# Nine matmuls on zeros per turn between TensorE's steps in a decoder layer

**Profile.** The page is one execution under the profiler, slowest core; times in us unless marked ns, Lnnn a source line. Parts: engine busy times, 40 slices in busy tenths (PEclk is TensorE's granted clock), DMA queues, the critical chain, the costliest instruction groups (busy, mean ns, idle before and its releaser), DMA issues.

```text
span 971.4 us, 19152 instructions
## 1 busy us (share of the span) xinstructions
PE 887.3 (91%) x6400; PEld 700.8 (72%) x6400; DVE 579.4 (60%) x1376; ACT 423.2 (44%) x833; POOL 350.7 (36%) x512
## 2 busy tenths in 40 slices
PE   2677999999999999999998989999999999999997
PEld 1555666666666676766665568987989889999996
DVE  4256768777787767777666335545544555454554
ACT  1122545555555555555454524434344343444432
POOL 4010114324443244422433414544544333343341
PEclk8557978987789777887767699999999999999999
DMA  7112221122211221212202024333334454444342
GB/s 211 25 49 73 74 67 42 54 65 74 67 43 44 75 75 45 60 49 75 76 2 80 3 78 131 130 130 130 131 130 130 142 170 152 136 149 138 130 130 97
DMA packets 62226, 88.89 MB, mean 92 GB/s; under 512 B 7297, under 2 KB 42321, under 8 KB 62161
## 3 DMA queue, kind: packets, MB, share of 16 engines
q1 hardware_dynamic: 62128, 88.03, 29.6%
q0 software_dynamic: 32, 0.02, 0.0%
HBM read 59.23 MB, written 2.38 MB: 63 GB/s over the span
## 4 chain that ended last, share of the span: by engine, by line
PE 80%; DVE 7%; ACT 6%; issue 4%; DMA 2%; SPq 1%; POOL 0%; DVEq 0%; ACTq 0%; POOLq 0%
PE bank L1070 20%; PE bank L1058 19%; PE bank L916 8%; PE bank L1001 8%; ACT xprobs L536 4%; PE bank L971 3%; PE bank L886 3%; PE bank L930 3%; PE bank L907 2%; PE bank L897 2%; DVE xnegmax L732 2%; PE bank L937 2%; PE bank L977 2%; PE bank L1009 2%; PE bank L978 1%
## 5 line engine op out<-in xcount | busy, mean ns | idle before, releaser
L1070 PE MATMUL bank<-Q,K 128*128 128x256 f32 x1088 | 201.7, 283 | 4.8 <-DVE XQK L830 4.7
L807 DVE SCALAR_TENSOR_TENSOR xprobs<-bank,probs 128x512 f32<-128x512 f32 x136 | 93.8, 690 | 171.9 <-PE bank L1058 160.7
L1070 PEld LDWEIGHTS bank<-Q,K 128*128 128x128 f32 x1088 | 177.6, 191 | 18.5 <-issue 5.3
L536 ACT ACTIVATE xprobs<-bank 128x512 f32<-128x512 f32 x256 | 143.8, 596 | 80.7 <-PE bank L916 76.3
L732 DVE TENSOR_REDUCE xnegmax<-bank 128x2 f32<-128x512 f32 x256 | 167.8, 681 | 16.7 <-PE bank L907 15.8
L586 ACT ACTIVATE K<-xprobs 128x512 fp32r<-128x512 f32 x136 | 86.1, 633 | 204.5 <-DVE xprobs L807 204.4
L1070 PE MATMUL bank<-Q,XQK 128*128 128x256 f32 x544 | 153.9, 283 | 0.0
L1058 PE MATMUL bank<-x_hi,Q 128*128 128x512 f32 x544 | 149.7, 396 | 3.9 <-DVE logits L796 1.1
L916 PE MATMUL bank<-XQK 32*128 32x256 f32 x512 | 119.1, 382 | 14.6 <-ACT xprobs L536 12.7
L464 POOL CAST Q<-w_sb 128x256 fp32r<-128x256 f32 x136 | 54.6, 402 | 211.8 <-PE bank L1070 206.3
L916 PEld LDWEIGHTS bank<-XQK 32*128 32x128 f32 x512 | 81.2, 233 | 52.5 <-ACT xprobs L536 31.6
(11 more groups left out here) (127 smaller groups left out, 1116.3 us busy)
## 6 DMA issues: line engine op xcount, KB each, us to landing
probs<-gates_dram SPq DMA_DIRECT2D x68, 512.0 KB, 3.7
w_sb<-experts SPq DMA_DIRECT2D x68, 256.0 KB, 2.7
XQK<-xqk_parts SPq DMA_DIRECT2D x48, 256.0 KB, 2.5
K<-qk_hi SPq DMA_DIRECT2D x32, 128.0 KB, 3.6
Q<-qk_hi SPq DMA_DIRECT2D x64, 64.0 KB, 3.4
ctx<-ctx_in SPq DMA_DIRECT2D x16, 128.0 KB, 2.1
K<-qk_lo SPq DMA_DIRECT2D x16, 128.0 KB, 3.3
Q<-qk_lo SPq DMA_DIRECT2D x32, 64.0 KB, 2.7
```

The costliest lines, as they stand in the source:

```text
L536: nc.scalar.activation(xprobs[:, :, n, :], exp_ring[slot][:].rearrange("p (k t) -> p k t", k=NX), ACT.Exp, scale=XSCALE).then_inc(x2c_done, 1)
L807: nc.vector.scalar_tensor_tensor(out=act1[u], in0=bank[4 + u][:], scalar=0.0, in1=groot[side][:, blk, :], op0=ALU.max, op1=ALU.mult).then_ ...
L1070: mm = pe.matmul(bank[tile // 2][:, (tile % 2) * D:(tile % 2 + 1) * D], r(a[u][:, t * P:(t + 1) * P]), r(w[side][:, 2:4, :]), start=False, ...
```

**Timings so far.**

- time, median of 3 runs (lowest to highest): 982.18 us (975.3 to 982.5)
- profiled execution, its own time: 973.75 us
- its span, first to last instruction: 971.4 us
- TensorE busy, share of the span: 91%
- VectorE, ScalarE, GpSimd busy: 60%, 44%, 36%
- mean granted TensorE clock: 0.875 of full
- chain that ended last: PE 80%, DVE 7%, ACT 6%, issue 4%, DMA 2%

**Computes.**

```python
x = x + attn(layernorm(x))             # 16 heads of 16: softmax(q k^T / 16) v, then wo
x = x + xattn(layernorm(x), ctx_2048)  # over the 256 features: 16 heads of 8 out of 128, softmax(q k^T / sqrt(128)) v, then Wo
x = x + ffn(layernorm(x))              # 32 experts, 6 a row by sigmoid routing with groups, and one shared:
                                       # sum over experts of gate * (relu(x W1^T)^2 W2^T)
```

**Modification.** A step `warm n` is put into TensorE's list at nine places. Each is one matmul of `zeros` (128x128) by `zeros` (128x512, bf16) into `pv_bank`, in the part of the turn between the copy of the self attention's sums out of that bank and the next fill, xpv 2. It signals nobody, and what it writes is not read. No other step changes its place relative to the others.

```diff
@@ ORDER["PE"], wrapped anew
-    pv 2 @2, pv 3 @2, x1c 6 @3, x1c 7 @3, x1c 8 @3, norm @2, x1c 9 @3, x1c 10 @3, x2c 8 @4, x2c 9 @4, attnT @2,
-    x2c 10 @4, x1c 11 @3, x2c 11 @4, wo @2, x2c 12 @4, x1c 12 @3, x1c 13 @3, x2c 13 @4, x1c 14 @3, x2c 14 @4,
-    x1c 15 @3, x2c 15 @4, xqk @2, gT @6, xpv 2 @4, xpv 3 @4, xv @3, xmT @3, p1 0 @1, xnorm 0 @4, p1 1 @1, xnorm 1 @4,
+    pv 2 @2, pv 3 @2, x1c 6 @3, x1c 7 @3, x1c 8 @3, norm @2, x1c 9 @3, x1c 10 @3, warm 0 @2, x2c 8 @4, x2c 9 @4,
+    warm 1 @2, attnT @2, warm 2 @2, x2c 10 @4, warm 3 @2, x1c 11 @3, x2c 11 @4, warm 4 @2, wo @2, warm 5 @2,
+    x2c 12 @4, x1c 12 @3, warm 6 @2, x1c 13 @3, x2c 13 @4, warm 7 @2, x1c 14 @3, x2c 14 @4, warm 8 @2, x1c 15 @3,
+    x2c 15 @4, xqk @2, gT @6, xpv 2 @4, xpv 3 @4, xv @3, xmT @3, p1 0 @1, xnorm 0 @4, p1 1 @1, xnorm 1 @4, x3T @5,
...
-            if fill not in bank_of:
+            if name != "warm" and fill not in bank_of:
...
+                elif name == "warm":
+
+                    if b == 0:
+                        pe.wait_ge(consts_set, 2)
+                    after(pe, pv_copied, b)
+                    pe.matmul(pv_bank[:], zeros[:, 0:P], zeros[:], start=True, stop=True)
```

More of the change, by code:

```diff
@@ L24 @@
     xpv 0 @4, xpv 1 @4, p2 0 @2, p2 1 @2, qk 0 @1, qk 1 @1, p2 2 @2, p2 3 @2, qk 2 @1, qk 3 @1, pv 0 @2, pv 1 @2,
-    pv 2 @2, pv 3 @2, x1c 6 @3, x1c 7 @3, x1c 8 @3, norm @2, x1c 9 @3, x1c 10 @3, x2c 8 @4, x2c 9 @4, attnT @2,
-    x2c 10 @4, x1c 11 @3, x2c 11 @4, wo @2, x2c 12 @4, x1c 12 @3, x1c 13 @3, x2c 13 @4, x1c 14 @3, x2c 14 @4,
-    x1c 15 @3, x2c 15 @4, xqk @2, gT @6, xpv 2 @4, xpv 3 @4, xv @3, xmT @3, p1 0 @1, xnorm 0 @4, p1 1 @1, xnorm 1 @4,
-    x3T @5, p1 2 @1, p1 3 @1, logits @5, xattnT @4, x2c 0 @3, x2c 1 @3, y @4, xT @0, x2c 2 @3, x1c 0 @2
+    pv 2 @2, pv 3 @2, x1c 6 @3, x1c 7 @3, x1c 8 @3, norm @2, x1c 9 @3, x1c 10 @3, warm 0 @2, x2c 8 @4, x2c 9 @4,
+    warm 1 @2, attnT @2, warm 2 @2, x2c 10 @4, warm 3 @2, x1c 11 @3, x2c 11 @4, warm 4 @2, wo @2, warm 5 @2,
+    x2c 12 @4, x1c 12 @3, warm 6 @2, x1c 13 @3, x2c 13 @4, warm 7 @2, x1c 14 @3, x2c 14 @4, warm 8 @2, x1c 15 @3,
+    x2c 15 @4, xqk @2, gT @6, xpv 2 @4, xpv 3 @4, xv @3, xmT @3, p1 0 @1, xnorm 0 @4, p1 1 @1, xnorm 1 @4, x3T @5,
+    p1 2 @1, p1 3 @1, logits @5, xattnT @4, x2c 0 @3, x2c 1 @3, y @4, xT @0, x2c 2 @3, x1c 0 @2
     """,
```

**Estimate beforehand.** TensorE was taken to set the time in the turns (busy 29.09 of 30.70 us). About 3.0 us clock return less 0.5 us cost gave 2.5 us a turn, 37 us over about 15 turns: 945 us, range 925 to 985 us.

**After the run.** The kernel now needs 0.98% more time.

The kernel with the nine matmuls took 987.45 us (median of 17 runs, 978.93 to 997.48), the kernel before 976.92 us (17 runs, 973.33 to 983.16): a ratio of 1.0098, 95% interval 1.0069 to 1.0127 (the ratio is of the fast runs alone and leaves out the three slowest of the 17, 993.92 us and more). It became 1% slower. The profiled execution took 982.38 us, one of its quicker ones.

A forecast was written before the change was run, and what follows sets the result against it.

The forecast's parts named there:

- What the clock gives back: wo, xqk, xpv 2 and 3 at full instead of half clock: 0.95, 0.95, 0.88 us; with small steps about 3.0 us a turn.
- What the nine cost: Nine 512-column matmuls on TensorE, 0.28 us each, at most 2.5 us; most falls into waits, 0.5 us on the path.
- Where the waits were thought to be: Where TensorE would wait for attnT, the scores or the second norm; most of the nine's at most 2.5 us falls there.
- Keeps the clock up in most turns: Nine matmuls fill some TensorE stops in and behind the x1c, x2c and small transposes stretch, keeping its clock up in most turns.
- The way to the other side: Clock falls as before; nine at half clock cost 5.0 us, half absorbed: 2.5 us a turn, about 1020 us; slower by over 1%: 0.17.
- the 0.55 us of that sum: Cost of one filler matmul at half clock, in the case that the clock falls as before: nine cost about 5.0 us.

**Why the prediction was wrong.**

The prediction was 945 us, 37 us below the 982.18 us of the first three runs; the kernel took 987.45 us against 976.92 us, 1% slower. The main cause: the nine matmuls use all 128 rows of TensorE, in a stretch where the kernel's own x1c and x2c matmuls use 32 rows each and run side by side. Each of the nine waits until those are through and lets none run beside it. With the same nine on 32 rows, all else equal, the kernel took 952.67 us, 2.8% less than the 979.71 us of the kernel before beside it.

Segments of a turn on TensorE's timeline, start to start, in us (in brackets the clock):

| | norm to attnT | attnT to wo | wo to xqk | xqk to gT | gT to xv | turn |
|---|---|---|---|---|---|---|
| before | 1.47 (full) | 1.81 (falls) | 5.15 (half) | 1.87 (half) | 3.09 (rises) | 30.73 |
| the change, clock held | 2.25 | 2.17 | 4.79 | 0.97 | 2.07 | 29.75 |
| the change, clock fell | 2.25 | 2.17 | 5.15 (falls) | 1.87 | 3.92 | 32.84 |
| 64 columns, 128 rows, turns from 273 us on | 1.88 (full) | 2.79 (falls) | 7.12 (half) | 1.87 | 3.1 to 3.3 | 34.2 |
| 64 columns, 32 rows, clock held | 1.47 | 1.57 | 3.82 | 0.97 | 2.06 | 27.36 |
| 512 columns, 32 rows, clock held | 1.47 | 1.76 | 3.82 | 0.97 | 2.07 | 27.53 |

Point by point:

- *What the clock gives back, put at 3.0 us a turn: right.* A turn at full clock with matmuls that cost next to nothing took 27.36 us, 30.73 - 27.36 = 3.37 us less than before. wo went from 2.08 to 1.13 us, xqk to gT from 1.87 to 0.97 us, gT to the next xv, with xpv 2 and 3 in it, from 3.09 to 2.07 us, as estimated within 0.15 us.
- *What the nine cost, put at 0.5 us on the path: this step failed.* They cost 29.75 - 27.36 = 2.39 us of a turn at full clock. An early turn shows the price without any other filler: from wo of the third batch to wo of the fourth the kernel before happened to keep its clock (0.98), and the nine made that turn 29.18 - 27.05 = 2.13 us longer (windows of before, then after):

```profile
105.47:132.52 27.05, 24.30 (x240) 17.61 (x239) 20.30 (x46) 16.01 (x33) 4.38 (x8) 0.98 0.27 70
...
105.21:134.39 29.18, 27.22 (x248) 19.32 (x248) 20.28 (x46) 16.23 (x33) 4.40 (x8) 1.00 0.24 63
```

The size of one was about right (0.28 us from the experts' matmul; issuing each twice cost 0.21 us more apiece), but I held that most of it would fall into waits. Issued twice, the nine more lengthened a turn by 1.92 us, so none of that was hidden. The Trainium skill's page "TensorE: Matmul & The Clock Gate" (section "Wait — 56ns, not 53.3ns?") gives 215.7 ns start to start for 512 columns at full clock, and the doubled run agrees with its 0.21 us. The other 2.39 - 1.92 = 0.47 us is the cut: norm to attnT holds two of the nine and grew by 0.78 us, of which two matmuls' columns are 0.43 us, and with an eighth of the columns it still grew by 0.41 us.
- *Where the waits were thought to be.* TensorE was busy 29.09 of 30.70 us before, so there were 1.6 us idle in a turn, 0.5 us of that ahead of norm, where none of the nine lies. The trace before also showed x1c and x2c beginning at the same time (318.73 and 318.75 us). I read the stretch as one in which TensorE stops; it was one in which short matmuls overlap. At half clock the cut costs more: with only 64 columns on 128 rows the nine cost 34.2 - 30.7 = 3.5 us a turn, and on 32 rows nothing (30.73 us).
- The Trainium skill's page "TensorEngine Tiling (Array Packing)" (section "Key Properties") says that different tiles can load weights and multiply in parallel, and that changing the tiling mode drains the engine. The traces agree: matmuls of 32 rows start within 0.02 us of one another, and a matmul of 128 rows stands alone between them.
- *"Keeps the clock up in most turns": it did in half of them.* The clock held in six of twelve turns. In the other six the clock fell later than before, at xqk or ahead of v, and with nine matmuls in the list such a turn took 31.3 to 32.8 us: it pays the price of the nine and still loses up to 32.84 - 29.75 = 3.1 us to the clock. A saving of about 1.0 us in one half of the turns and a loss of 0.6 to 2.1 us in the other is the even middle of the stage; a worse start (1.9 us) and the end of the stage (5.6 us) make the rest of the 1%.
- *The way to the other side* that I had named, a clock that falls as before and matmuls at half clock that cost 2.5 us a turn, 1020 us in all, has the right kind of price but the wrong condition: the clock rose, and the price was paid at full clock too. With only the four behind wo, where the clock does fall as before, the kernel took 1023.91 us, and each of the four cost 0.87 us, against the 0.55 us of that sum.

What stays open: why the clock holds in one turn and falls in the next of the same kernel. The runs show that it does, not what decides it. The kernel before can hold it too: one of ten executions took 953.6 us at a mean clock of 0.912, about the time of the kernel with the nine on 32 rows. What those nine bring is that all four of its executions took 949 to 954 us.

**What to carry to other kernels.**

Before matmuls are put in to keep the clock up, look at the timeline of the stretch for matmuls that start at the same moment: in this kernel a filler had to use the same rows-by-columns form as they do (32 x 128; it shared the last quarter of the rows with every fourth step), or it cost more than its columns. Price a filler by what it delays, not by the engine's idle share: issue each twice, and the growth of a turn tells whether a further one would hide in a wait (here none did). The doubling does not show the cut, which the first set had already made: it gave 1.92 of the 2.39 us. And sum the clock's return and the price apart, each by turns at one clock, since a mean over turns that hold and turns that fall hides both.

**What the runs showed of the hardware that was not expected.**

- A short matmul can cost more than itself: at half clock each 64-column matmul on 128 rows cost 1.97 / 4 = 0.49 us between x1c and x2c, and on 32 rows nothing measurable (wo to xqk 5.16 us with four of them, 5.15 us without).
- Nine 512-column matmuls on a quarter of the rows held the clock in most turns: a mean of 0.914 to 0.926 over the span in four executions, against 0.912 to 0.933 in 17 with 128 rows. No difference by the rows that they use shows there.
- The fall of the clock is not settled by the program alone. With 64-column matmuls on 32 rows one and the same execution had seven like turns of 30.7 us in which it fell, and then four of 27.3 us in which it held; one of ten executions of the kernel before beside the first experiments took 953.6 us at a mean clock of 0.912, where the others had 0.867 to 0.880.
